# The second expert network: chosen token rows sorted into 48 one-expert tiles instead of all tokens through all experts

## What was changed

The second expert network becomes two stages. First the shared network: 12 units as before, but both halves of a group are summed in PSUM by one chain of 18 matmuls for each tile of 128 tokens, and VectorE adds each group into `h` once. During these units VectorE works out the choice of experts, and for each token two places in a DRAM buffer `slots`: one for the chosen expert of lower number and one for that of higher number. Each of the two classes has 24 tiles of 128 rows, each tile of one expert, 48 tiles in all (36 would hold the 4608 chosen pairs without any filling up). GpSimd then scatters the normalised rows with 36 indexed DMAs of 128 rows, each row with its token number behind it, 1056 bytes. SyncE stores `h`, and brings the slots back, two tiles to a load. TensorE turns the rows, multiplies them with the weights of the tile's expert (chosen by a register), turns the result and makes the down product; ScalarE and VectorE take turns in scaling it into `yb`. GpSimd adds each tile to the output in DRAM by an indexed DMA that accumulates, 48 in all. Before the second class it waits until all additions of the first have landed. Unused rows of the slots point behind the 2304 output rows; they are filled with their numbers by two stores ahead of the second layer. Semaphores of the stages are merged, with no change in what they order.

```diff
+SLOT = 24
+NTILE = 2 * SLOT
+NPAIR = NTILE // 2
+RW = 264
+NXG = 4
+NYR = 6
...
+        sp.wait_ge(s["syn_lo"], 1)
+        for c in range(2):
+            sp.dma_start(slots[c * SLOT * P:(c + 1) * SLOT * P, :], A["pads"]).then_inc(s["d_pad"], 16)
...
-        with sp.Fori(0, NG) as g:
-            sp.wait_ge(s["f1_acc"], NE * (g + 1) + NSHARED[1])
-            sp.dma_start(out[:, ds(g * GT, GT), :], h[:, ds(g * GT, GT), :]).then_inc(s["d_out"], 16)
+        def base_out(g):
+            sp.wait_ge(s["u_acc"], U1 + g + 1)
+            sp.dma_start(rows_out[:, g * GT:g * GT + GT, :], h[:, g * GT:g * GT + GT, :]).then_inc(s["d_out"], 16)
+        def pair_in(q):
+            if q == 0:
+                sp.wait_ge(s["r_sa"], 16 * NT)
+            if q == NPAIR // 2:
+                sp.wait_ge(s["r_sb"], 16 * NT)
+            if q >= NXG:
+                sp.wait_ge(s["r_T"], q - NXG + 1)
+                sp.wait_ge(s["r_id"], q - NXG + 1)
+            sp.dma_start(xg[:, q % NXG, :, :], slots[2 * q * P:2 * (q + 1) * P, :].rearrange("(a p) c -> p a c", a=2)).then_inc(s[f"d_xg{q % NXG}"], 16)
+        for g in range(NG - 1):
+            base_out(g)
+        pair_in(0)
+        pair_in(1)
+        base_out(NG - 1)
+        for q in range(2, NPAIR):
+            pair_in(q)
         sp.wait_ge(s["d_out"], 16 * NG)
+        for n in range(NYR):
+            sp.wait_ge(s[f"r_y{n}"], 32 * (NPAIR // NYR))
...
+        row_at = bass.IndirectOffsetOnAxis
+        pool.wait_ge(s["d_pad"], 32)
+        pool.wait_ge(s["n_xn"], STAGE["p"] + NG)
+        pool.wait_ge(s["f1_pos"], 1)
+        for c in range(2):
+            for j in range(NT):
+                pool.indirect_dma_start(slots[:, :], row_at(ap=posI[:, c, j:j + 1], axis=0), xaug[:, j, :], None,
+                                        bounds_check=NTILE * P - 1, oob_is_err=True).then_inc(s[("r_sa", "r_sb")[c]], 16)
+        pool.wait_ge(s["d_out"], 16 * NG)
+        for q in range(NPAIR):
+            if q == NPAIR // 2:
+                for n in range(NYR):
+                    pool.wait_ge(s[f"r_y{n}"], 32 * (q // NYR))
+            pool.wait_ge(s[f"r_ye{q % 2}"], q // 2 + 1)
+            pool.wait_ge(s["r_id"], q + 1)
+            for a in range(2):
+                pool.indirect_dma_start(out[:, :], row_at(ap=ids[:, q, a:a + 1], axis=0), yb[:, q % NYR, a, :], None,
+                                        bounds_check=TOK + SLOT * P - 1, oob_is_err=True, compute_op=ALU.add).then_inc(s[f"r_y{q % NYR}"], 16)
...
+            def weighted(q):
+                act.wait_ge(s["r_dn"], q + 1)
+                if q == 0:
+                    act.wait_ge(s["f1_wt"], 1)
+                wait(act, s[f"r_y{q % NYR}"], 32 * (q // NYR))
+                for a in range(2):
+                    ins = A_(yb[:, q % NYR, a], PS[:, 6 + q % 2, a * D:a * D + D], ACT.Copy, scale=tile_w[:, 2 * q + a:2 * q + a + 1])
+                ins.then_inc(s[f"r_ye{q % 2}"], 1)
+            row_high(0)
+            row_high(1)
+            for i in range(NPAIR + 2):
+                if i < NPAIR:
+                    gate(i)
+                if 0 <= i - 1 < NPAIR:
+                    mid_high(i - 1)
+                if i >= 2 and i % 2 == 0:
+                    weighted(i - 2)
+                if i + 2 < NPAIR:
+                    row_high(i + 2)
...
+        def places(b):
+            two = lambda t: t[:, :, :].rearrange("p c e -> p (c e)")
+            before, total = PS[:, 2 + b, GW:GW + 2 * CL], PS[:, 2 + b, GW + 2 * CL:GW + 4 * CL]
+            own(V.tensor_tensor(more[:, :, :], total.unsqueeze(2).broadcast_to([P, 2 * CL, NT]), srt_part(0).unsqueeze(1).broadcast_to([P, 2 * CL, NT]), ALU.is_gt))
+            own.settle()
+            own(V.tensor_reduce(two(ntile), more[:, :, :], AX_X, ALU.add))
+            own.settle()
+            own(V.tensor_tensor(below[:, :, :, :], ntile[:, :, :].unsqueeze(2).broadcast_to([P, 2, CL, CL]),
+                                srt_part(1).rearrange("p (e f) -> p e f", e=CL).unsqueeze(1).broadcast_to([P, 2, CL, CL]), ALU.mult))
+            own.settle()
+            own(V.tensor_reduce(first[:, :, :], below[:, :, :, :], AX_X, ALU.add))
+            own.settle()
+            own(V.scalar_tensor_tensor(out=two(rbase), in0=two(first), scalar=float(P), in1=srt_part(2), op0=ALU.mult, op1=ALU.add))
+            own.settle()
+            own(V.tensor_tensor(two(rbase), before, two(rbase), ALU.add))
+            own.settle()
+            own(V.tensor_tensor(place[:, :, :, :], run0[:, :, PADJ:PADJ + NT, :], rbase[:, :, :].unsqueeze(2).broadcast_to([P, 2, NT, CL]), ALU.add))
...
+            V.tensor_scalar(posI[:, :, :], pos[:, :, :], -1.0, None, ALU.add).then_inc(s["f1_pos"], 1)
...
+            def accumulate(g):
+                z = slice(g * GT, g * GT + GT)
+                dve.wait_ge(s["u_dn"], U1 + g + 1)
+                V.tensor_tensor(h[:, z, :], group_ps(4 + 2 * (g % 2)), h[:, z, :], ALU.add).then_inc(s["u_acc"], 1)
+            for n in range(NSHARED[1]):
+                if n == ROW_N:
+                    dve.wait_ge(s["u_gu"], U1 + n + 1)
+                    places(n % 2)
+                if n == SUM_N:
+                    dve.wait_ge(s["u_gu"], U1 + n + 1)
+                    average(n % 2)
+                gated(n, n % 2)
+                if n >= 3 and n % 2:
+                    accumulate((n - 3) // 2)
+                low(n, n % 2)
+                if n == 0:
+                    dve.wait_ge(s["f_sig"], 2)
+                    compare(rsc, rra, 0, NE // 2)
+                if n == 1:
+                    compare(rsc, rra, NE // 2, NE // 2)
+                    count(rra, r1, r2)
+                if n == 2:
+                    sides()
+                if n == 3:
+                    running()
+                if n == ROW_N:
+                    tile_table()
+                if n == 6:
+                    chosen(r2, rsc, r3, r1)
+                    weigh(r3, r1, 1e-8, rsv[:, :, :])
+                if n == 7:
+                    totals()
+                if n == SUM_N:
+                    tile_weights()
+            accumulate(NG - 1)
...
+            def row_low(q):
+                dve.wait_ge(s["r_xh"], q + 1)
+                V.tensor_tensor(xsl[:, q % 2], PS[:, q % 2, :].rearrange("p (a k c) -> p a k c", a=2, k=KC), xsh[:, q % 2].bitcast(F32), ALU.subtract).then_inc(s["r_xl"], 1)
+                V.tensor_copy(ids[:, q, :], xg[:, q % NXG, :, D:D + 1].squeeze(2).bitcast(I32)).then_inc(s["r_id"], 1)
+            def gated(q):
+                dve.wait_ge(s["r_silu"], q + 1)
+                wait(dve, s["r_A"], q - 1)
+                V.tensor_tensor(ar[:, q % 2], sgr[:, q % 2], PS[:, 2 + q % 2, :].rearrange("p (a u i) -> p a u i", a=2, u=2)[:, :, 1, :], ALU.mult).then_inc(s["r_mul"], 1)
+            def mid_low(q):
+                dve.wait_ge(s["r_ah"], q + 1)
+                V.tensor_tensor(alr[:, q % 2], PS[:, 4 + q % 2, 0:2 * P].rearrange("p (a c) -> p a c", a=2), ahr[:, q % 2].bitcast(F32), ALU.subtract).then_inc(s["r_al"], 1)
+            def weighted(q):
+                dve.wait_ge(s["r_dn"], q + 1)
+                wait(dve, s[f"r_y{q % NYR}"], 32 * (q // NYR))
+                for a in range(2):
+                    ins = V.tensor_scalar(yb[:, q % NYR, a], PS[:, 6 + q % 2, a * D:a * D + D], tile_w[:, 2 * q + a:2 * q + a + 1], None, ALU.mult)
+                ins.then_inc(s[f"r_ye{q % 2}"], 1)
+            dve.wait_ge(s["f1_wt"], 1)
+            row_low(0)
+            row_low(1)
+            for i in range(NPAIR + 2):
+                if i < NPAIR:
+                    gated(i)
+                if 0 <= i - 1 < NPAIR:
+                    mid_low(i - 1)
+                if i >= 2 and i % 2:
+                    weighted(i - 2)
+                if i + 2 < NPAIR:
+                    row_low(i + 2)
...
-            xn_("p", g, xnp[:, g % 2])
+            xn_("p", g, xaug[:, g * GT:g * GT + GT, 0:D])
         for g in range(NG):
             residual(g)
+        own(V.tensor_copy(xaug[:, :, D:RW].bitcast(I32), tokid[:, :, :]))
+        for t in (run0, run1):
+            own(V.memset(t[:, :, 0:PADJ, :], 0.0))
+        own(V.memset(side[:, :, 0:1, :], 0.0))
...
+            def down(g):
+                pe.wait_ge(s["u_al"], U1 + 2 * g + 2)
+                wait(pe, s["u_acc"], U1 + g - 1)
+                if g == 0:
+                    pe.wait_ge(s["f1_lraw"], 1)
+                for t in range(GT):
+                    c = slice(t * P, t * P + P)
+                    ins = split3(PS[:, 4 + 2 * (g % 2) + t // 2, (t % 2) * D:(t % 2) * D + D],
+                                 [(ah1[:, (2 * g + f) % 4, c], al1[:, (2 * g + f) % 4, c], Dh[:, NE + f], Dl[:, NE + f]) for f in range(2)])
+                ins.then_inc(s["u_dn"], 1)
+            for n in range(NSHARED[1]):
+                gate_up(n)
+                if n >= 2 and n % 2 == 0:
+                    down(n // 2 - 1)
+            down(NG - 1)
...
+            def rows(q):
```

(231 more changed lines are left out.)

246 lines of the change are left out of this document (135 added, 111 removed).

## The computation

```python
logits = xf @ gate_w.T + lb_bias
scores = jax.nn.sigmoid(logits.astype(jnp.float32))
topw, topi = jax.lax.top_k(scores, K)                     # K = 2 of E = 8
topw = (topw / (topw.sum(-1, keepdims=True) + 1e-08)).astype(x.dtype)
out = jnp.zeros_like(xf)
for e in range(E):
    m = topi == e
    sel = m.any(axis=-1)
    cnt = m.sum()
    wmean = (topw * m).sum() / jnp.maximum(cnt, 1).astype(topw.dtype)
    y = _mlp(xf, expert_gate_w[e], expert_up_w[e], expert_down_w[e])
    out = out + jnp.where(sel[:, None], y * wmean, jnp.zeros((), x.dtype))
out = out + _mlp(x, shared_gate_w, shared_up_w, shared_down_w)   # shared width 256
# _mlp(x, g, u, d) = silu(x @ g.T) * (x @ u.T) @ d.T, expert width 128
```

## Where the time went without the edit

| | before |
|---|---|
| median of 3 runs | 802.16 us |
| lowest, highest | 799.18 us, 805.79 us |
| profiled execution, first to last instruction | 794.9 us |
| mean granted TensorE clock | 0.994 of full speed |
| TensorE matmul busy | 747.5 us (94%) |
| VectorE busy | 575.8 us (72%) |
| ScalarE busy | 338.1 us (43%) |
| GpSimd busy | 132.0 us (17%) |

### Its profile

One profiled execution on the slowest core, in us unless ns is written; L12 is line 12 of the kernel. 1 busy time (PEld: TensorE's weight loads), 2 busy tenths in 40 slices (PEclk: granted clock), 3 DMA queues, 4 the chain that ended last, 5 costly groups with the idle time before them and its releaser, 6 DMA issues.

```text
span 794.9 us, 14170 instructions
## 1 busy us (share of the span) xinstructions
PE 747.5 (94%) x5032; PEld 608.4 (77%) x5032; DVE 575.8 (72%) x1234; ACT 338.1 (43%) x599; POOL 132.0 (17%) x123
## 2 busy tenths in 40 slices
PE   5889996999999999999999999999989999999997
PEld 4569984899999999865444444444758999999997
DVE  7976767597777778856666666667786877777776
ACT  1234445433333333316677776665433333333332
POOL 0125561000000000170032352222620000000000
PEclk9999998999999999999999999999999999999999
DMA  8500000000000000084246564201300000000000
GB/s 330 215 1 1 1 1 1 1 1 1 1 0 0 0 0 0 2 202 101 75 87 120 78 121 100 37 19 60 152 0 1 1 1 22 1 19 20 20 20 20
DMA packets 21605, 36.38 MB, mean 46 GB/s; under 512 B 6348, under 2 KB 17004, under 8 KB 21048
## 3 DMA queue, kind: packets, MB, share of 16 engines
q1 hardware_dynamic: 16760, 33.12, 15.3%
q10 hardware_dynamic: 4800, 2.66, 1.9%
HBM read 25.79 MB, written 9.95 MB: 45 GB/s over the span
## 4 chain that ended last, share of the span: by engine, by line
PE 81%; DVE 13%; issue 2%; ACT 2%; DMA 1%; POOL 1%; DVEq 0%; POOLq 0%
PE PS L1313 18%; PE PS L1315 17%; PE PS L1314 17%; PE PS L1596 8%; PE PS L1571 5%; PE PS L1580 5%; PE PS L1604 3%; PE PS L1687 2%; DVE MX L1225 1%; DVE stats L907 1%; PE PS L1321 1%; DVE xn L916 1%; PE PS L1411 1%; PE PS L1654 1%; DVE xTl L1002 1%
## 5 line engine op out<-in xcount | busy, mean ns | idle before, releaser
L1133 DVE SCALAR_TENSOR_TENSOR h<-PS,cmb,h 128x256 f32 (+1 forms) x342 | 144.5, 478 | 9.4 <-PE PS L1315 2.4
L1225 DVE TENSOR_REDUCE MX<-PS 128x2 f32<-128x576 f32 x144 | 108.6, 756 | 58.5 <-PE PS L1580 57.6
L709 ACT ACTIVATE PR<-PS 96x768 f32<-96x768 f32 x144 | 115.9, 807 | 55.3 <-PE PS L1571 54.8
L1113 DVE TENSOR_TENSOR aa<-sg,PS 128x384 f32<-128x384 f32 x114 | 63.1, 553 | 76.1 <-ACT sg L648 75.7
L648 ACT ACTIVATE sg<-PS 128x384 f32<-128x384 f32 x114 | 56.1, 492 | 144.7 <-PE PS L1315 144.6
L652 ACT ACTIVATE ah<-aa 128x384 fp32r<-128x384 f32 x114 | 60.0, 527 | 91.1 <-DVE aa L1113 91.1
L1313 PE MATMUL PS<-xTh,W1h 128*128 (+1 forms) x240 | 80.8, 337 | 0.0
L1315 PE MATMUL PS<-xTl,W1h 128*128 (+1 forms) x240 | 80.4, 335 | 0.0
L1314 PE MATMUL PS<-xTh,W1l 128*128 (+1 forms) x240 | 80.4, 335 | 0.0
L1313 PE MATMUL PS<-xTh,W0h 128*128 (+1 forms) x216 | 72.7, 337 | 0.2 <-DVE aa L1113 0.2
L1315 PE MATMUL PS<-xTl,W0h 128*128 (+1 forms) x216 | 72.4, 335 | 0.0
(11 more groups left out here) (250 smaller groups left out, 1583.1 us busy)
## 6 DMA issues: line engine op xcount, KB each, us to landing
QS<-scrH SPq DMA_DIRECT2D x28, 144.0 KB, 4.2
W1raw<-in_w SPq DMA_DIRECT2D x2, 1920.0 KB, 9.3
W0raw<-in_w SPq DMA_DIRECT2D x1, 3456.0 KB, 11.4
scrH<-qh SPq DMA_DIRECT2D x8, 432.0 KB, 2.4
scrL<-ql SPq DMA_DIRECT2D x8, 432.0 KB, 2.6
wD<-in_wD SPq DMA_DIRECT2D x1, 2304.0 KB, 11.7
out_tokens<-h SPq DMA_DIRECT2D x6, 384.0 KB, 2.3
x_in<-in_x SPq DMA_DIRECT2D x4, 512.0 KB, 5.5
```

Source lines behind the costliest of these rows:

```text
L709: A_(PR[0:KT, ca:cb + 1:cb - ca, :], PS[0:KT, b:b + 2, 0:CW], ACT.Exp).then_inc(s["e_exp"], 1)
L1113: V.tensor_tensor(aa[:, b], sg[:, b], PS[:, 2 + b, 0:GW], ALU.mult).then_inc(s[f"f{L}_mul"], 1)
L1133: ins = V.scalar_tensor_tensor(out=hj, in0=PS[:, b + t // 2, (t % 2) * D:(t % 2) * D + D], scalar=cmb[:, ds(g * GT + t, 1), e:e + 1].squee ...
L1225: V.tensor_reduce(MX[:, hf, z:z + NSH // 2 + 1:NSH // 2], PS[:, b:b + 2, 0:POS], AX_X, ALU.max).then_inc(s["e_mx"], 1)
```

## Forecast, written ahead of the run

GpSimd's serial chain was to bound the last stage: from 628 us, 36 scatters to 671 us, 48 additions to 729 us, landings and first wait to 737 us, plus 7 us to the median and some for unevenness: 748 us, range 722 to 805 us.

## On the chip

New time over old: 0.9746, so faster.

| | before | after |
|---|---|---|
| median | 800.67 us (4 runs) | 778.90 us (4 runs) |
| lowest, highest | 798.09, 805.79 us | 778.22, 781.39 us |
| ratio, 95% interval | | 0.9746 [0.9714, 0.9779] |
| profiled execution: span (own time) | 794.9 us | 779.6 us (781.39 us) |

The change makes the kernel 21.8 us faster; 53 to 54 us were forecast. A run's time lies 1.8 us above its span (781.39 against 779.6 us). So the profile before, with 794.9 us, is of an execution near 797 us, faster than its median, while the profile after is of the slowest of four: the two spans understate the difference.

A forecast was written before the change was run, and what follows sets the result against it.

The forecast's parts named there:

- The work taken away: Last stage, TensorE: 48 expert units, 151 us, leave; 24 pairs of tiles at 2.8 us, 68 us, come.
- the price of an issue: GpSimd's 84 indexed DMAs in the last stage: 1.2 us each, scatters and additions alike, half of a plain store's 2.3 us.
- the pair: TensorE's work for two tiles: 18 matmuls at 0.12 us and 6 transposes at 0.69 us together, 2.8 us.
- unevenness: Some us added, beside the 7 us from span to median, to the chain's end near 737 us.
- The shared units: Start of the last stage: 38 us, slowed to perhaps 45 us by about forty small dependent VectorE operations.
- Waits at the ends: GpSimd's chain: two landings and the first pair's wait move its end from 729 us to near 737 us.
- From the span to the median: Whole kernel: the median exceeds the profiled span by 7 us, added to the chain's end.
- The strongest way to slower: Indexed DMAs hold GpSimd 2.3 us each, 193 us for 84, timed near 830 us; slower by over 1% had chance 0.14.
- the break-even: GpSimd's time for each indexed DMA at which the change gains nothing: near 1.9 us.

## Looking back

### Why the prediction was right in its structure and wrong in size

**Main cause.** The kernel became 21.8 us faster (800.67 to 778.90 us) since TensorE lost 48 of the last stage's 60 units, and no faster since the end passed to another engine. In the last stage GpSimd issues 84 indexed DMAs one after another, and that chain sets the end: 36 scatters at 1.30 us and 48 accumulating additions at 1.85 us, 139 us from the first issue to the last with 3 us between the classes. With the additions alone made plain stores the kernel took 759.75 us instead of 778.90 us. 17 of these 19 us come after the first scatter, where that edit acts: so much of the gain went into the price of accumulating.

**The work taken away: right.** 48 expert units at 3.14 us were said to leave TensorE, and 24 pairs of tiles at 2.8 us to come. TensorE's work for a pair is indeed 2.80 us where the expert is fixed, and VectorE and ScalarE spent 2.2 and 1.8 us on a pair, as estimated. One reading was loose: 60 units of 3.14 us from 601 us on end at 789.6 us and not at the span's end of 794.9 us, with the last down products and the store behind them; no term of the forecast rests on it.

**The step that failed: the price of an issue.** The forecast did see that the chain of GpSimd's DMAs, and not TensorE, sets the end. Its price was guessed at 1.2 us for scatters and additions alike, as half of a plain store's 2.3 us to landing. The scatters took 1.30 us, close; the additions 1.85 us. 48 x 0.65 = 31 us, as much as the whole miss of 778.9 - 748 = 31 us; that the two agree is luck, as told below. The guess had no row of the same thing under it, and it treated a store and an addition as one. The idea behind it, that GpSimd pays for making 128 row descriptors, was wrong as well: with 64 rows an addition still took 1.41 of 1.55 us, and with half the bytes just as long. It is mostly a price for the DMA: with straight lines through 64 and 128 rows drawn on to zero rows, 1.26 us for an addition and 0.84 us for a plain store, plus 0.30 us between two issues, and 2.2 and 1.0 ns for a row. What GpSimd does in that time these runs do not show.

The Trainium skill, "DMA: Bandwidth & Descriptors", section "Anatomy of one DMA", says of descriptor generation that its time is small and variable, and that many descriptors can be emitted before their added cost shows. The rows agree in part: 64 rows more cost only 0.07 to 0.14 us, but one indexed DMA of 128 rows held GpSimd for 0.97 us as a plain store and for 1.55 us as an addition, and that is not small here. The Trainium skill's "Perfetto Trace Analysis", section "DMA Instruction — SWDGE (GPSIMD)", says that such an instruction's recorded end is the last descriptor, not the data's arrival; the rows agree, with bars of 1.55 us and data that land 3.8 us after issue (median).

**A second step that failed, hidden by the first: the pair.** TensorE needed 3.40 us a pair, not 2.8 us. The sum left out that it loads two expert numbers into registers for each pair, 0.60 us during which its weight load stands still. In the change as it was GpSimd never waited for a scaled tile, so this cost nothing there; with plain stores it set the end, and with the experts fixed as well the time fell on to 749.52 us. From the first scatter to the end of the span the three kernels took 145.0, 128.4 and 117.7 us: the two terms are 17 and 11 of the 31 us that were missed. (The additions' price alone gives 17 us and not 31 us, since TensorE at 3.40 us a pair takes the end over.)

**Luck in the sum.** That 748 us is met within 2 us once both terms are gone, and that the additions alone make up the whole miss, hangs on other terms that cancel. In the profiled execution the first scatter came 6.6 us later than forecast (634.55 against 628 us; in the other traces with the change 0.7 to 3.7 us later), the scatters took 4 us more, and the ends 1.5 us more. Against these 12 us stand the 11 us that were added to the chain's end for the step from span to median and for unevenness, where the median came out 0.7 us below this profile's span.

**The shared units: too low, without effect.** 45 us were forecast, 54 us measured (608.93 to 662.74 us), 16 us more than the units alone; 9.1 of these are six waits of TensorE for the low halves of the hidden rows. Scatters began 26 us after the stage's start, as forecast (27 us), and those set the chain.

**Waits at the ends: near in sum, with one term not foreseen.** For the wait between the classes, the first pair's wait and the landing of the last additions 8 us were allowed. GpSimd waited 3.1 us between the classes, and the last addition had landed 2.1 us after its issue ended. The other 4 us of the end are new: with everything landed by 775.2 us, the program waited until 779.3 us for the DRAIN that closes GpSimd's queue, which in the kernel before had long ended.

**From the span to the median: too much.** 7 us were added to the span for it, and 4 us for unevenness. A run lies only 1.8 us above its own span (781.39 against 779.6 us); the rest was that the profile before is of an execution faster than the median.

**The strongest way to slower did not come.** It took 2.3 us for each of 84 DMAs; their mean pitch was (47 + 89) / 84 = 1.6 us, below the break-even of 1.9 us.

**Not the cause:** the filling of the slots, two stores of 3168 KB, gave a ratio of 0.9998 [0.9969, 1.0026] when added to the kernel before. Whether two tiles joined in one addition would pay the fixed price once was not tried.

### What to carry to other kernels

Replacing dense work by sorted rows moves the bound from the matmuls to whoever issues the indexed DMAs: count these, price a store and an accumulating addition separately by a row of the same form, and put the product beside the matmul time saved. A price per DMA speaks for fewer and fuller DMAs, which no run here tried, and not for shorter rows. When an engine picks an operand by a register, its load belongs into the sum of that engine.

### What was not expected of the hardware

- An accumulating indexed DMA of 128 rows holds GpSimd for 1.55 us, a plain one for 0.97 us, and halving the row from 1024 to 512 bytes changes nothing (1.549 us).
- Two register loads a pair cost TensorE 0.60 us (3.40 against 2.80 us); the one pair with no load ahead of it started without the gap, though its weights are chosen by register too.
- The DRAIN that closes GpSimd's queue ended 6.2 to 7.0 us after the issue of its last indexed DMA had ended, in all six kernels with the change, and 4.1 to 5.5 us after SyncE had seen the last data land. So the end of a program that ends in indexed DMAs came later than its data; what the DRAIN waits for is not shown.
- After a gap in which TensorE was busy for 0.64 of 2.00 us, its granted clock fell to 0.50, the lower of its levels of 1.2 and 2.4 GHz, though it was fully busy again from 510 us on; it was at 1.00 again from 524 us on, and in between eight matmuls of the attention took 1.12 us where they take 0.62 us at full clock.
